# Expert weights of the next layer: both clamps as wide steps with broadcast limits on VectorE, the scaled product wide on GpSimd

**Profiler page.** How to read it: one execution, slowest core, us unless ns; L and a number is a source line. 1 busy time by engine, 2 the same in 40 slices (tenths; PEclk the granted TensorE clock), 3 DMA queues, 4 the chain that set the end, 5 groups by cost and what they waited for, 6 DMA issues and landing times. The chain is left out here.

```text
span 2581.2 us, 51630 instructions
## 1 busy us (share of the span) xinstructions
PE 1739.1 (67%) x16960; PEld 1328.4 (51%) x16961; DVE 1538.9 (60%) x3225; ACT 1209.2 (47%) x2930; POOL 1391.2 (54%) x1549
## 2 busy tenths in 40 slices
PE   3899981654557611788348888888306999999950
PEld 1566761333346511455225666666205888888840
DVE  3777762788956654566858888888402333333333
ACT  2667751466647631455335655565103444444420
POOL 5555562486735586343157877887272333333346
PEclk9999996767778755899679999999657999999985
DMA  4756533324356334300100000000226301111135
GB/s 117 210 159 165 165 85 109 113 71 147 130 190 203 125 97 150 153 0 0 41 7 1 1 1 1 1 1 1 88 104 248 119 33 41 41 41 36 38 124 152
DMA packets 145635, 226.24 MB, mean 88 GB/s; under 512 B 77760, under 2 KB 104640, under 8 KB 138176
## 3 DMA queue, kind: packets, MB, share of 16 engines
q1 hardware_dynamic: 120416, 165.87, 19.8%
q0 software_dynamic: 13824, 37.77, 4.6%
q10 hardware_dynamic: 11232, 20.45, 2.4%
HBM read 114.15 MB, written 109.90 MB: 87 GB/s over the span
## 5 line engine op out<-in xcount | busy, mean ns | idle before, releaser
L2821 POOL TENSOR_TENSOR ex_ul<-ex_u,ex_uh 128x256 f16<-128x256 f32 x273 | 182.8, 670 | 365.9 <-ACT ex_uh L2860 365.9
L2910 DVE SCALAR_TENSOR_TENSOR ex_u<-ex_silu,ex_scales,bank 128x256 f32<-128x256 f32 x273 | 131.1, 480 | 232.6 <-ACT ex_silu L2855 154.6
L989 POOL TENSOR_SCALAR ew_stage<-ew_stage,ew_lowest,ew_highest 128x128 f32<-128x128 f32 x216 | 188.5, 883 | 41.3 <-ACT ew_stage L981 31.3
L2860 ACT CAST ex_uh<-ex_u 128x256 f16<-128x256 f32 x273 | 110.5, 405 | 204.8 <-DVE ex_u L2910 193.4
L1016 PE MATMUL bank<-ident,ew_stage 128*128 128x128 f32 x336 | 73.6, 369 | 192.6 <-DVE ew_stage L1005 150.3
L219 PE MATMUL bank<-ex_weights,ex_uh 128*128 x546 | 149.0, 273 | 23.8 <-POOL ex_ul L2821 23.7
L1016 PEld LDWEIGHTS bank<-ident,ew_stage 128*128 128x128 f32 x336 | 53.3, 189 | 209.3 <-issue 155.5
L2855 ACT ACTIVATE ex_silu<-bank,ex_scales 128x256 f32<-128x256 f32 x273 | 129.0, 473 | 67.5 <-PE bank L221 65.3
L2974 PE MATMUL bank<-ex_xh,ex_weights 128*128 128x256 f16 x546 | 149.9, 274 | 7.9 <-SPq L2811 6.1
L2363 ACT ACTIVATE b_s<-bank,b_minus_max 128x128 f32<-128x128 f32 x256 | 92.0, 392 | 131.5 <-DVE b_minus_max L2468 131.5
L219 PE MATMUL bank<-ex_xh,ex_weights 128*128 128x256 f16 x546 | 149.6, 274 | 0.0
(11 more groups left out here) (450 smaller groups left out, 6265.8 us busy)
## 6 DMA issues: line engine op xcount, KB each, us to landing
qr<-a_qr SPq DMA_DIRECT2D x32, 1024.0 KB, 4.5
ew_stage<-in_L_ffn_w SPq DMA_DIRECT2D x24, 896.0 KB, 6.8
wx<-ew_turned SPq DMA_DIRECT2D x8, 2240.0 KB, 10.3
ex_weights<-wx SPq DMA_DIRECT2D x8, 2240.0 KB, 9.2
a_srel<-qr SPq DMA_DIRECT2D x64, 256.0 KB, 4.7
f_xn<-routed_rows SPq DMA_DIRECT2D x39, 256.0 KB, 2.9
expert_rows_out<-f_silu_and_u SPq DMA_DIRECT2D x39, 256.0 KB, 2.1
expert_rows_in<-a_zero_rows SPq DMA_DIRECT2D x6, 1664.0 KB, 14.9
```

What stands on the lines that cost most here:

```text
L989: self.core.nc.gpsimd.tensor_scalar(x, x, self.col(self.lo, j)[:, g:g + 1], self.col(self.hi, j)[:, g:g + 1], ALU.max, ALU.min).then_inc(s ...
L2821: nc.gpsimd.tensor_tensor(ul[:, j % SL, :], uu[:, j % SL, :], uh[:, j % SL, :], ALU.subtract)\
L2910: nc.vector.scalar_tensor_tensor(uu[:, j % SL, :], sil[:, j % SL, :], sc[:, j // FB, FB + j % FB:FB + j % FB + 1], bk.tile(("p", j))[:, MT ...
```

**Timings so far.**

| | us |
|---|---|
| median of three runs | 2587.56 |
| the profiled execution | 2582.96 |
| its span in the trace | 2581.2 |
| busy: TensorE, VectorE, ScalarE, GpSimd | 1739.1, 1538.9, 1209.2, 1391.2 |

**Task.**

```python
E, TOPK, FFN = (8, 2, 896)
QMAX, GS = 15.0, 128
def qgroup(w):
    shp = w.shape
    w2 = w.reshape(-1, GS)
    wmax = jnp.max(w2, -1, keepdims=True)
    wmin = jnp.min(w2, -1, keepdims=True)
    scales = jnp.clip(wmax - wmin, 1e-05, None) / QMAX
    base = jnp.clip(jnp.round(-wmin / scales), 0.0, QMAX)
    wq = (jnp.clip(jnp.round(w2 / scales) + base, 0.0, QMAX) - base) * scales
    return wq.reshape(shp)
...
for e in range(E):
    up = jax.nn.silu(hn @ qgroup(w1[e]).T) * (hn @ qgroup(w3[e]).T)
    moe = moe + rw[:, e:e + 1] * (up @ qgroup(w2[e]).T)
```

**Change tried.** Before, each of the 14 groups of a third was clamped by an instruction of its own, with two per-partition scalars as limits: nine on GpSimd, one step after the other behind the rounding, and five on VectorE. VectorE then subtracted the rounding constant and multiplied by the scale in two instructions of seven groups. After, VectorE does the lower clamp and then the upper one (with the subtraction of the rounding constant in it), each in one instruction over all 14 groups with a broadcast limit, in sub-steps 0 and 1 of the step of lag 4. GpSimd does the plain product with the broadcast scale in two instructions of seven groups, in sub-steps 2 and 4 of the same step; before, its clamps had lag 3. The transpositions keep their place.

```diff
     def vector(self, dve, j, sub, bk):
-        if sub == 0 and self.real(j - self.CLIP_LAG):
-            self.clipped_v(dve, j - self.CLIP_LAG)
-        if sub < 2 and self.real(j - self.TURN_LAG):
-            self.scaled(dve, j - self.TURN_LAG, sub)
+        if sub < 2 and self.real(j - self.CLIP_LAG):
+            self.clipped(dve, j - self.CLIP_LAG, sub)
...
     def gpsimd(self, pool, j, sub):
-        if self.real(j - self.ROUND_LAG) and sub > 0:
-            self.clipped(pool, j - self.ROUND_LAG, range((sub - 1) * self.POOL_CLIPS // 5, sub * self.POOL_CLIPS // 5))
+        if self.real(j - self.CLIP_LAG) and sub in (2, 4):
+            self.scaled(pool, j - self.CLIP_LAG, sub // 2 - 1)
...
-        then(v.tensor_scalar(hi, base, -1.0, ROUND + QMAX, ALU.mult, ALU.add))
+        then(v.tensor_scalar(hi, base, -1.0, QMAX, ALU.mult, ALU.add))
...
-    def clipped(self, pool, j, gs):
-        pool.wait_ge(self.s_small.sem, self.s_small.value(j // 3, 7))
-        for g in gs:
-            pool.wait_ge(self.s_round.sem, self.s_round.value(j, g))
-            x = self.st[:, j % self.SLOTS, g, :]
-            self.core.nc.gpsimd.tensor_scalar(x, x, self.col(self.lo, j)[:, g:g + 1], self.col(self.hi, j)[:, g:g + 1],
-                                              ALU.max, ALU.min).then_inc(self.s_clip.sem, 1)
-
-    def clipped_v(self, dve, j):
-        dve.wait_ge(self.s_round.sem, self.s_round.value(j, self.PART - 1))
-        for g in range(self.POOL_CLIPS, self.PART):
-            x = self.st[:, j % self.SLOTS, g, :]
-            self.core.nc.vector.tensor_scalar(x, x, self.col(self.lo, j)[:, g:g + 1], self.col(self.hi, j)[:, g:g + 1],
-                                              ALU.max, ALU.min).then_inc(self.s_clip_v.sem, 1)
-
-    def scaled(self, dve, j, half):
+    def clipped(self, dve, j, upper):
+        x, limit = self.st[:, j % self.SLOTS, :, :], self.col(self.hi if upper else self.lo, j)
+        if upper:
+            dve.wait_ge(self.s_clip.sem, self.s_clip.value(j, 0))
+        else:
+            dve.wait_ge(self.s_round.sem, self.s_round.value(j, self.PART - 1))
+        self.core.nc.vector.scalar_tensor_tensor(x, x, ROUND if upper else 0.0, limit.unsqueeze(2).to_broadcast([P, self.PART, P]),
+                                                 ALU.subtract, ALU.min if upper else ALU.max).then_inc(self.s_clip.sem, 1)
+
+    def scaled(self, pool, j, half):
         gs = slice(half * FB, (half + 1) * FB)
-        dve.wait_ge(self.s_clip.sem, self.s_clip.value(j, min(gs.stop, self.POOL_CLIPS) - 1))
-        if half:
-            dve.wait_ge(self.s_clip_v.sem, self.s_clip_v.value(j, self.PART - self.POOL_CLIPS - 1))
+        pool.wait_ge(self.s_clip.sem, self.s_clip.value(j, 1))
         x = self.st[:, j % self.SLOTS, gs, :]
-        self.core.nc.vector.scalar_tensor_tensor(x, x, ROUND, self.col(self.by, j)[:, gs].unsqueeze(2).to_broadcast([P, FB, P]),
-                                                 ALU.subtract, ALU.mult).then_inc(self.s_sc.sem, 1)
+        self.core.nc.gpsimd.tensor_tensor(x, x, self.col(self.by, j)[:, gs].unsqueeze(2).to_broadcast([P, FB, P]), ALU.mult)\
+            .then_inc(self.s_sc.sem, 1)
```

**Estimate beforehand.** GpSimd was taken to set the pace in the gather stage and VectorE in the dense stage. 2587.6 - 17 (gather) - 2 (dense issue gaps) gave about 2568 us, range 2552 to 2585 us.

**After the run.** The kernel needs nearly the same time, 0.44% more.

The changed kernel takes 2593.86 us (median of nine runs, 2590.44 to 2597.7) against 2583.24 us for the kernel before, a ratio of 1.0044 with a 95% interval of 1.0029 to 1.006. It is slower by about 11 us; 2568 us was forecast.

A forecast was written before the change was run, and what follows sets the result against it.

The forecast's parts named there:

- The gather stage: Gather stage, GpSimd: twelve products at 1.85 us, 22 us, replace 39.7 us of clamps, 17 us less on the path.
- VectorE should keep up.: Gather stage: VectorE has 55 us of waiting to fill, and each gather may run four tiles ahead.
- The dense stage: Dense stage, VectorE: loses and gains 4.1 us per third, so unchanged but for some 2 us from fewer issue gaps.
- The 2 us counted for fewer gaps between instructions: Dense stage: five fewer issue gaps per third on VectorE, some 2 us saved over the stage.
- The routed stage: Routed stage: GpSimd has slack and VectorE's sub-steps only become more even; nothing counted.
- The way to the other side: Engines disturb each other: dense clamps stretched add 13 us, slowed products cancel gather gain, about 2600 us; slower by over 0.5%: 0.08.

**Why the prediction was wrong.**

Forecast were 2568 us and a gain of 19 us; measured were 2593.86 us against 2583.24 us. The sum started from 2587.56 us, the median of three runs, 4.3 us above the median of nine; that is a small part of the miss. The main cause is a new wait that the prediction didn't look for, and a second, smaller one a misread row.

**The gather stage.** The prediction took GpSimd's 39.7 us of clamps as 22 us of wide products and counted the difference, 17 us, as gain. The durations were right: twelve products took 20.5 us. The step that failed is that they would lie on GpSimd back to back. The old clamps on GpSimd needed ScalarE's rounding and, once per expert, VectorE's limits, and neither held them up (0.6 us of idle time before 45 clamps). The new product needs VectorE's upper clamp of the sub-step just before. VectorE reaches it only after adding the rows of the gathers before, and GpSimd, in order, holds the next gathers until then. In the changed kernel GpSimd stood 25.2 us at these products, at four of the six thirds, and the stage took 131.0 us in place of 125.0. With the products of the last six thirds moved a few sub-steps later, and all work the same, the waits were 0.2 us, the stage 114.4 us, and the program 2576.21 us, 17.7 us less than the changed kernel and faster than the kernel before (ratio 0.9977, interval 0.9963 to 0.9991). The kernel before with such a wait added, and nothing else, took 2600.45 us (ratio 1.0052), 15.1 us more in this stage. That is the main cause, shown from both sides. The order that it rests on stands in the Trainium skill, "Perfetto Trace Analysis", section "Tensor Engine Instruction (MATMUL, LD_WEIGHTS)": "ACT/DVE/GPSIMD are strict FIFO". The trace agrees, with no gather issued in the 5.96 us in front of a product.

**"VectorE should keep up."** Two reasons were given for it: 55 us of waiting to fill, and gathers that may run four tiles ahead. VectorE still waits 56.9 us for rows in the changed kernel, but that time is no slack for the clamp, which stands behind those very additions: before the longest wait of GpSimd, 9.69 us, VectorE spent 4.33 us waiting for rows. And the ring does allow four tiles, but while GpSimd waits for VectorE the lead is used up: at three of the four waits VectorE had added every gathered row before the next gather was issued, at the fourth one tile was left.

**The dense stage.** Counted as unchanged, with 2 us of gain from fewer instructions; it grew by 7.1 us. The mechanism, that VectorE's busy time sets this stage, was right, but a term was mis-sized. Five small clamps were put at 5 x 0.386 us from the column of the mean, while back to back on one engine they overlap and cost 0.30 us each (16.5 us busy for 55). So 3.6 us per third became 4.04 us, some 0.45 us over about 12 thirds, 5 us. The work that replaces the products comes at lag 4 in place of 5, which puts another third of it, some 2 us, into this stage. Both are estimates; VectorE's busy time in the stage grew by 6.1 us. With the lower clamp made over only half of its groups the stage was 9.6 us shorter than in the changed kernel, so it follows VectorE's work. Waiting for clamps by GpSimd costs it little: with all of GpSimd's products a few sub-steps later that waiting fell from 105 to 59 us, and VectorE's idle time in the stage only from 37.0 to 35.9 us. (The stage still grew, by 6.9 us, as the products now held up a few of VectorE's tiny steps.) With a like wait alone in the kernel before it grew by 3.3 us. The 2 us counted for fewer gaps between instructions didn't come: VectorE was idle for 36 us before and 37 us after.

**The routed stage.** Nothing was counted; it took 2.2 us less in the one pair of traces, too little to build on: with the products of the last six thirds alone moved, which leaves this stage's program as it was, it took 165.7 us against 163.4 us.

**The way to the other side** was said to be disturbance between the two engines. It isn't the main reason why this kernel is slower: the wide clamps took 2.01 to 2.03 us in the dense stage and weren't stretched. In the gather stage VectorE's additions to `h` did take longer, 37.4 us for 62 against 31.0 us for 60; but with the products of the last six thirds moved later they took 51.6 us for 64, and the stage was still 16.6 us shorter than in the changed kernel. What share disturbance has in the 25.2 us of waiting wasn't measured apart. It did keep the corrected kernel from the full 17 us: without the waits, issuing the 64 gathers took 77.1 us in place of 69.3 us. That is 8 us of the 19 us that the products save on GpSimd, and the stage ended 10.6 us shorter than before the change.

Together: in the gather stage -10.6 us for cheaper GpSimd work and +16.6 us for the wait, in the dense stage +7.1 us, in the routed stage -2.2 us, which makes +10.9 us from the traces against 10.6 us between the medians. The routed stage alone moved by 2.3 us between two traces of the same program in it, so the sum is no closer than some 2 us.

**What to carry to other kernels.**

When work moves between two engines that run in order, price the new wait as well as the new durations: see how many steps behind its producer the consumer stands, and what else (here the gathers) stands behind the consumer. Put the consumer as late as its own readers allow, at least where its engine must run ahead. For short instructions in a row take busy time divided by count, not the mean of one, since the mean counts time in which two of them overlap twice; here that was 0.30 against 0.386 us.

**What the runs showed of the hardware.**

Some instructions of VectorE and GpSimd keep each other out while they run. Under a wide VectorE clamp (2.02 us, data and limit both tensors) a gather's issue on GpSimd took 2.48 us in place of 0.95 us. Two additions to `h` that met a GpSimd product of 1.69 us took 3.13 us in place of 1.00 us. Three tiny copies on VectorE, usually 0.17 to 0.42 us, took 1.32 to 2.40 us, and a step with constants, usually 0.19 us, took 4.03 us, where they met a pair of products (3.33 us): each ended within 0.06 us of the pair's end. The reductions over 1,792 elements kept their 2.01 us, in the changed kernel also where a product ran beside them. The Trainium skill says in "GPSIMD Engine Reference", section "1. Specifications", that the memory interfaces of GpSimd are shared with VectorE, with contention for VectorE instructions that run in a two-port mode or have two inputs in the on-chip memory. The traces agree for the clamps and the additions, which have two such inputs, and for the reductions, which have one and weren't slowed. Which mode the tiny steps ran in, no view of the profile shows.

GpSimd needed 1.69 us for a product of 896 elements with a broadcast factor (1.68 us in the dense stage), less than the 1.85 us estimated from a step of 1,024 elements.
